# A written order for the last four FFN tiles, and another order of loads, transposes and products in the opening

### What is the reference?

```python
def attn(query, key, value, pos, mask):          # key = value = context
    q = (query @ Wq).reshape(nb, S, 32, 128); k, v = (key @ Wk), (value @ Wv)   # 8 KV heads
    q, k = rope(q, pos), rope(k, pos)
    scores = q @ k.T / sqrt(128)
    scores = where(mask == 0, -1e9, scores)
    return (softmax(scores) @ v).reshape(nb, S, 32 * 128) @ Wo

def ffn(x):
    routing = softmax(x @ gate_w.T, axis=1)      # 8 experts
    return (x * (routing @ in_scale)) @ sign(weight).T * (routing @ out_scale) + bias

x = x + attn(layernorm(x), ctx, ctx, pos, mask)  # x: (32, 64, 512) f32
x = x + ffn(layernorm(x))
```

### What does the change do?

At the end, the loop of ten staggered steps goes. Each engine has a written list, `last_tiles`. TensorE does the four output products on end, then the transposes, logits, routing transposes, scales and products of the four tiles in a hand-made order, the products of a tile split into those on the high part and those on the low part. VectorE makes the low parts of the last two tiles' scaled inputs, and adds the last tile's residual; GpSimd did both. In the opening, positions are loaded as 16 rows of 128 instead of 128 columns, worked on in rows, and transposed by TensorE into a PSUM bank; GpSimd splits the low parts of K's and V's weights between the gathers of the rope table; the transposes of the gathered rows come behind those of x instead of ahead of V's first products; TensorE does 4 and 6 products on the identity instead of 8 and 12; and the loads of x and context are dealt to the two queues otherwise.

```diff
-        pos_i = sb("pos_i", [P, TILES], I32)
-        pos_f, pos_w = sb("pos_f", [P, TILES]), sb("pos_w", [P, TILES])
+        pos_i, pos_f = msk[0:TILES, 0, :], sb("pos_f", [P, TILES])
+        pos_r, pos_w = rows[0:TILES, 0:P], rows[0:TILES, P:2 * P]
...
-        V_BANK, FIRST_V_BANK = [chunk[1], o_ps[0]], [chunk[0], o_ps[1]]
+        V_BANK, FIRST_V_BANK = [chunk[1], o_ps[0]], [chunk[0], sc_ps]
...
-        ROWS_BANK, SGN_BANK, GATE_BANK = [tr_ps, o_ps[0]], [o_ps[0], sc_ps, tr_ps, aux], o_ps[1]
+        ROWS_BANK, SGN_BANK, GATE_BANK = [o_ps[0], o_ps[1]], [o_ps[0], sc_ps, tr_ps, aux], o_ps[1]
...
-        def run_slots(eng, slot, last_step, newest_first=False):
+        def run_slots(eng, slot, last_tiles):
             for q in range(QT):
                 quarter(eng, slot, q, q > 0, q < QT - 1)
             slot(last_attention)
-            last_slot = Slot(QT, 1, False, False)
-            for turn in range(PAIRS + LAST_STEPS - 1):
-                tiles = [p for p in range(PAIRS) if 0 <= turn - p < LAST_STEPS]
-                if newest_first or turn < PAIRS:
-                    tiles.reverse()
-                else:
-                    tiles.sort(key=lambda p: turn - p == PRODUCT_STEP)
-                for p in tiles:
-                    last_step(last_slot, turn - p, p)
+            last_tiles(Slot(QT, 1, False, False))
...
-                        for p in range(2):
+                        for p in (1, 3):
                             sp.dma_start(acc[:, p, :], row_of(x_t, p)).then_inc(x_first_in[p], 16)
...
+                sp.wait_ge(pos1, 1)
...
-            for p in range(2):
+            for p in (0, 2):
                 sp.dma_start(c_first[:, p, :], row_of(ctx_t, p)).then_inc(c_first_in[p], 16)
...
+                split_lo(s, 4)
                 rope_sum(s, 0)
-                split_lo(s, 4)
...
-            def last_step(s, step, p):
-                f, place, b = last_tile(p)
-                if step == 0 and p == 0:
-                    wait_alone(pool, roped, SLOTS * KQ)
-                    nc.gpsimd.memset(swp[:, 0, :], 0.0).then_inc(route_ok, 1)
-                if step == 0:
-                    f_root(f, b)
-                if step == 4 and p == 0:
-                    pool.wait_ge(fn_ok, TILES)
-                    add_bias(*last_tile(0)[:2])
-                    add_bias(*last_tile(1)[:2])
-                if step == 5:
-                    xs_lo_split(f, b)
-                    if p < 2:
-                        add_bias(*last_tile(p + 2)[:2])
-                if step == 8:
-                    add_residual(f, place, b)
+            def last_tiles(s):
+                f0, f1, f2, f3 = (last_tile(p) for p in range(PAIRS))
+                wait_alone(pool, roped, SLOTS * KQ)
+                nc.gpsimd.memset(swp[:, 0, :], 0.0).then_inc(route_ok, 1)
+                f_root(f0[0], f0[2])
+                add_bias(f0[0], f0[1])
+                f_root(f1[0], f1[2])
+                add_bias(f1[0], f1[1])
+                f_root(f2[0], f2[2])
+                f_root(f3[0], f3[2])
+                xs_lo_split(f0[0], f0[2])
+                xs_lo_split(f1[0], f1[2])
+                add_bias(f2[0], f2[1])
+                add_bias(f3[0], f3[1])
+                pool.wait_ge(biased, TILES)
+                add_residual(*f0)
+                add_residual(*f1)
+                add_residual(*f2)
...
-                split_lo(first, 1)
-                pool.wait_ge(consts, 1)
-                pool.wait_ge(x_st3, PAIRS)
-                nc.gpsimd.tensor_tensor(s_rstd[:, :], s_var[:, :], half[:, :], ALU.pow).then_inc(x_st4, PAIRS)
-                split_lo(first, 2)
+                    if p == 2:
+                        split_lo(first, 1)
+                        split_lo(first, 2)
+                        pool.wait_ge(consts, 1)
+                        pool.wait_ge(x_st3, PAIRS)
+                        nc.gpsimd.tensor_tensor(s_rstd[:, :], s_var[:, :], half[:, :], ALU.pow).then_inc(x_st4, PAIRS)
                 split_lo(first, 3)
                 wait_alone(pool, rows_tr, PAIRS)
...
-                act.wait_ge(y_ok, f + 1)
+                if b is at_end[PAIRS - 1]:
+                    act.wait_ge(y_ok_end, 1)
+                else:
+                    act.wait_ge(y_ok, f + 1)
                 nc.scalar.dma_start(row_of(out_t, f), b.y).then_inc(out_done, 16)
...
-            def last_step(s, step, p):
-                f, _, b = last_tile(p)
-                if step == 0 and p == 1:
-                    out_hi(last_attention, 2)
-                    out_hi(last_attention, 3)
-                piece = [None, f_transposed, router_exp, route_hi, xs_split, out_scales, None, None, None, store][step]
-                if piece:
-                    piece(f, b)
+            def last_tiles(s):
+                tiles = [(f, b) for f, _, b in (last_tile(p) for p in range(PAIRS))]
+                t0, t1, t2, t3 = tiles
+                out_hi(last_attention, 2)
+                out_hi(last_attention, 3)
+                f_transposed(*t0)
+                f_transposed(*t1)
+                f_transposed(*t2)
+                router_exp(*t0)
+                router_exp(*t1)
+                route_hi(*t0)
+                f_transposed(*t3)
+                router_exp(*t2)
+                route_hi(*t1)
+                xs_split(*t0)
+                out_scales(*t0)
+                route_hi(*t2)
+                router_exp(*t3)
+                xs_split(*t1)
+                route_hi(*t3)
+                out_scales(*t1)
+                out_scales(*t2)
+                xs_split(*t2)
+                out_scales(*t3)
+                xs_split(*t3)
+                for f, b in tiles:
+                    store(f, b)
...
+                split_hi(first_slot, 3)
+                for p in range(PAIRS):
+                    act.wait_ge(x_tr, p + 1)
+                    copy(xT_hi[:, :, bass.ts(p, P)], by_chunk(X_BANK[p])).then_inc(x_hi, 1)
                 for i in range(PAIRS // 2):
                     act.wait_ge(rows_tr, 2 * i + 2)
                     scaled(cosT[:, bass.ts(i, 2 * P)], ROWS_BANK[i][:, 0:2 * P])
                     scaled(sinT[:, bass.ts(i, 2 * P)], ROWS_BANK[i][:, 2 * P:4 * P]).then_inc(rope_ok, 2)
-                split_hi(first_slot, 3)
                 v_hi_split(first_slot, 0)
-                for p in range(PAIRS):
-                    act.wait_ge(x_tr, p + 1)
-                    copy(xT_hi[:, :, bass.ts(p, P)], by_chunk(X_BANK[p])).then_inc(x_hi, 1)
                 v_hi_split(first_slot, 1)
-            nc.scalar.dma_start(pos_i[:, :], pos.rearrange("(n b) s -> (b s) n", b=2),
-                                allow_slow_non_contiguous=True).then_inc(pos_in, 16)
-            for p in (2, 3):
+            nc.scalar.dma_start(pos_i, pos.rearrange("(n b) s -> n (b s)", b=2)).then_inc(pos_in, 16)
+            for p in (1, 3):
                 nc.scalar.dma_start(c_first[:, p, :], row_of(ctx_t, p)).then_inc(c_first_in[p], 16)
-            for p in (2, 3):
+            for p in (0, 2):
                 nc.scalar.dma_start(acc[:, p, :], row_of(x_t, p)).then_inc(x_first_in[p], 16)
...
-            def last_step(s, step, p):
-                f, place, b = last_tile(p)
-                if step == 0:
+            def last_tiles(s):
+                t0, t1, t2, t3 = (last_tile(p) for p in range(PAIRS))
+                def add_and_stats(tile, p):
                     add_out(s, p)
                     dve.wait_ge(added, (s.U - 2) * PAIRS + p + 1)
-                    f_stats(f, place, b)
-                    if p == 0:
-                        out_lo(last_attention, 2)
-                        out_lo(last_attention, 3)
-                        dve.wait_ge(route_ok, 1)
-                    f_norm(f, place, b)
-                if step == 2:
-                    router_max(f, b)
-                    routing(f, b)
-                if step == 3:
-                    route_lo(f, b)
-                if step == 4:
-                    scale_in(f, b)
-                if step == 7:
-                    finish(f, b)
+                    f_stats(*tile)
+                def xs_lo_here(tile):
+                    f, _, b = tile
+                    dve.wait_ge(xs_h, f + 1)
+                    nc.vector.tensor_tensor(b.xs_lo, b.tile_T, b.xs_hi.bitcast(F32), ALU.subtract).then_inc(xs_l_end, 1)
+                add_and_stats(t0, 0)
+                out_lo(last_attention, 2)
+                out_lo(last_attention, 3)
+                dve.wait_ge(route_ok, 1)
+                f_norm(*t0)
+                add_and_stats(t1, 1)
+                add_out(s, 2)
+                f_norm(*t1)
+                dve.wait_ge(added, (s.U - 2) * PAIRS + 3)
+                f_stats(*t2)
+                add_out(s, 3)
+                f_norm(*t2)
+                dve.wait_ge(added, (s.U - 2) * PAIRS + 4)
+                f_stats(*t3)
+                router_max(t0[0], t0[2])
+                router_max(t1[0], t1[2])
```

(135 more changed lines are left out.)

### Where does the old version spend its time?

How to read it: one execution, slowest core, us unless ns; L and a number is a source line. 1 busy time by engine, 2 the same in 40 slices (tenths; PEclk the granted TensorE clock), 3 DMA queues, 4 the chain that set the end, 5 groups by cost and what they waited for, 6 DMA issues and landing times.

```text
span 1154.6 us, 22903 instructions
## 1 busy us (share of the span) xinstructions
PE 1137.1 (98%) x7932; PEld 959.8 (83%) x7932; DVE 812.0 (70%) x1359; ACT 535.4 (46%) x1736; POOL 709.0 (61%) x589
## 2 busy tenths in 40 slices
PE   8999999999999999999999999999999999999996
PEld 8878888888888888888888888888888888888775
DVE  5876876667677676777777676676767766766664
ACT  3654453544445355353554444444443454444432
POOL 5755676655567565666655667555666656676425
PEclk9999999999999999999999999999999999999997
DMA  8333442233323133343332232243232222223200
GB/s 232 110 88 99 113 132 82 83 100 88 97 79 105 55 99 91 99 121 94 112 87 66 84 100 91 75 122 89 76 107 83 74 73 82 83 73 94 71 2 37
DMA packets 136371, 105.29 MB, mean 91 GB/s; under 512 B 12712, under 2 KB 111016, under 8 KB 136288
## 3 DMA queue, kind: packets, MB, share of 16 engines
q1 hardware_dynamic: 128848, 93.72, 28.1%
q10 hardware_dynamic: 6672, 8.40, 2.4%
q0 software_dynamic: 768, 2.10, 0.6%
HBM read 100.00 MB, written 4.19 MB: 90 GB/s over the span
## 4 chain that ended last, share of the span: by engine, by line
PE 91%; DVE 4%; issue 2%; ACT 1%; POOL 1%; DMA 1%; ACTq 0%; POOLq 0%; DVEq 0%
PE chunk L1181 22%; PE chunk L1183 21%; PE chunk L1182 21%; PE duo_ps L1245 6%; PE duo_ps L1170 3%; PE o_ps L1268 2%; PE aux L1170 2%; PE duo_ps L1268 1%; PE chunk L1225 1%; DVE swp L910 1%; PE o_ps L1227 1%; PE o_ps L1225 1%; PE o_ps L1226 1%; PE chunk L1227 1%; PE chunk L1226 1%
## 5 line engine op out<-in xcount | busy, mean ns | idle before, releaser
L455 POOL TENSOR_TENSOR w_lo<-raw,w_hi 128x512 fp32r<-128x512 f32 x192 | 247.8, 1304 | 303.3 <-ACT w_hi L591 303.1
L910 DVE TENSOR_TENSOR swp<-chunk,sinT 64x512 f32<-64x512 f32 x320 | 220.3, 688 | 65.0 <-PE chunk L1183 31.4
L591 ACT ACTIVATE w_hi<-raw 128x512 fp32r<-128x512 f32 x192 | 116.4, 629 | 279.0 <-PE chunk L1183 202.7
L1181 PE MATMUL chunk<-xT_hi,w_hi 128*128 128x512 f32 x512 | 206.7, 404 | 0.0
L1183 PE MATMUL chunk<-xT_hi,w_lo 128*128 128x512 f32 x512 | 200.3, 391 | 0.0
L1182 PE MATMUL chunk<-xT_lo,w_hi 128*128 128x512 f32 x512 | 199.7, 390 | 0.0
L1181 PE MATMUL chunk<-wo_hi,oT_hi 128*128 128x512 f32 x496 | 197.0, 397 | 1.2 <-DVE oT_lo L844 1.2
L1183 PE MATMUL chunk<-wo_hi,oT_lo 128*128 128x512 f32 x496 | 193.6, 390 | 0.0
L1182 PE MATMUL chunk<-wo_lo,oT_hi 128*128 128x512 f32 x496 | 193.3, 390 | 0.0
L462 POOL TENSOR_TENSOR qT<-qT,swp 128x512 f32<-128x512 f32 x128 | 165.3, 1303 | 39.7 <-DVE qT L912 39.7
L628 ACT ACTIVATE probs<-scores,neg_max 128x64 f32<-128x64 f32 x512 | 170.5, 336 | 40.8 <-DVE neg_max L866 40.7
(11 more groups left out here) (260 smaller groups left out, 2055.5 us busy)
## 6 DMA issues: line engine op xcount, KB each, us to landing
raw<-in_L_xattn_Wq SPq DMA_DIRECT2D x128, 256.0 KB, 2.8
raw<-in_L_xattn_Wo SPq DMA_DIRECT2D x128, 256.0 KB, 2.7
raw<-in_L_xattn_Wk SPq DMA_DIRECT2D x32, 256.0 KB, 2.9
raw<-in_L_xattn_Wv SPq DMA_DIRECT2D x32, 256.0 KB, 3.1
acc<-in_x ACTq DMA_DIRECT2D x14, 256.0 KB, 2.7
x_tile<-in_x SPq DMA_DIRECT2D x12, 256.0 KB, 2.9
c_tile<-in_ctx SPq DMA_DIRECT2D x12, 256.0 KB, 3.1
result<-y ACTq DMA_DIRECT2D x12, 256.0 KB, 2.0
```

The lines of the kernel that those rows point to most:

```text
L455: nc.gpsimd.tensor_tensor(lo, raw[:, r, :], hi.bitcast(F32), ALU.subtract).then_inc(wsplit_lo, 1)
L591: return nc.scalar.activation(dst, src, ACT.Copy)
L910: last = nc.vector.tensor_tensor(swp[to, k, :], bank[of, :], sinT[to, here], ALU.mult)
L1181: nc.tensor.matmul(bank, a_hi, b_hi, start=i == 0, stop=False)
```

### How long did it take before?

| | us |
|---|---|
| median of 3 runs | 1156.3 (1155.65 to 1156.32) |
| the profiled execution's own time | 1156.45 |
| its span | 1154.6 |
| TensorE busy | 1137.1 (98%) |
| VectorE / ScalarE / GpSimd busy | 812.0 / 535.4 / 709.0 |
| first real projection product begins | 14.43 |
| last output product of the attention begins | 1125.43 |

### What did the forecast say?

The middle was taken as bound by TensorE and untouched, so only the two edges could pay: 1156.3 - 6.7 (end) - 1.6 (opening) = 1148.0 us, range 1144.0 to 1152.0.

### Did it help?

Change in run time: -0.32%.

The changed kernel takes 1151.8 us, the median of five runs (1150.6 to 1154.9), against 1155.8 us before (1155.6 to 1156.3): 4.0 us less, a ratio of 0.9968 with a 95% interval of 0.9957 to 0.9979. It is faster by more than 0.2%, but by a little less than half of the 8.3 us that were forecast. Its runs lie further apart than those of before (1150.6, 1150.7 and 1151.8, then 1154.2 and 1154.9 us), and the profiled one is the run of 1154.2 us, with a span of 1151.7 us against 1154.6.

The account below looks back on a forecast made before the run.

Parts of the forecast that it names:

- TensorE's idle products end 2 us earlier and K's projection follows: Opening: of 12 idle products, run as 24 instructions over 4.13 us, six end about 2 us earlier; K's projection follows.
- This carries through, less 0.4 us; the opening gives 1.6 us: Opening: V's weights, x's norm and saturated loads eat part; 1.6 us reaches the end, as TensorE has no slack between.
- The end gives 6.7 us: Last tiles: 2.5 us off the stall, 3.5 us from the higher clock, 0.7 us from VectorE's residual add.
- the 2.3 us put on their order: End: output products run on end, so the last tile's norm no longer waits for transposes and logits, some 2.3 us.
- The stall was put at 2.5 us saved: End: TensorE starves during layernorm and routing of the last tiles, standing 3.53 us before the first input scales; 2.5 us saved.
- The clock was to give 3.5 us back: End, 1130 to about 1143 us: 10.5 us of low-level work would cost half at high level; 3.5 of 5 us gained.
- VectorE's add in place of GpSimd's gives 0.7 us: Behind the last product: VectorE's residual add near 0.7 us replaces GpSimd's 1.26 after 0.27 idle; 0.7 us gained.
- The strongest way to slower: fixed lists make one engine hold up TensorE, both edges at half clock, about 1159 us: Both edges: VectorE, waiting in its list, holds up TensorE; fewer idle products keep the clock up; about 1159 us; slower 0.03.

### Why was the prediction wrong: the opening's forecast gain was a loss?

**Main cause.** The end of the change alone took 6.5 us off (1150.0 against 1156.5 us), the opening alone put about 2 us on (1158.2 us, ratio 1.0018, interval 1.0008 to 1.0027), and both together came out at 4.0 us off. The opening loses because GpSimd, which works its list in order, issues the fourth gather of rope rows behind two low parts of V's weights and the root of the variances, at 14.93 us; before the change it was issued at 12.60. It lands 6.76 us after its issue. TensorE needs it for transposes that stand ahead of V's second products, stops for 2.74 us, and in that stop, in the profiled run, the granted clock falls from 1.00 to 0.50. With the fourth gather issued ahead of the low parts, at 10.89 us, and nothing else altered, the kernel took 1148.8 us (ratio 0.9929 to the kernel before, where the full change has 0.9968, a difference of 4.5 us), the stop was gone, the clock stayed at 1.00, and the first Q projection began 4.1 us earlier in the trace; 1.2 us more came at the end of that trace, where nothing was altered.

**"TensorE's idle products end 2 us earlier and K's projection follows": right, and more.** It began at 9.22 us instead of 14.43, and 2.1 of these 5.2 us are the fewer idle products: from the first of them to K's projection it took 1.8 us instead of 3.9. Part of that is the clock, at its half level during most of the old ones: in the trace with the end of the change alone the same 24 instructions took 2.84 us instead of 4.13. The other 3.1 us, which the forecast did not have, are the context's transposes, done that much earlier. The transposed load of positions is the likely reason: from issue to landing it took 2.3 us, where the load with positions in columns took 4.9, and the gathers, which need the positions, and the context loads behind it on the same queue came earlier. The Trainium skill, "DMA: Bandwidth & Descriptors", at "Why small descriptors are slow (HBM only)", says that each packet carries a fixed cost; the two landing times agree, and so does the count of packets under 512 bytes in the first 25 us, 1496 instead of 3533, though other loads moved as well and no run here changed the positions' layout alone.

**"This carries through, less 0.4 us; the opening gives 1.6 us": this step failed.** The sum took the first projection's earlier start for an earlier start of all that comes after, with a small discount for V's weights, x's norm and full DMA engines. What decides is when TensorE can run through without a stop, and that is set by the last of four inputs: context, V's weights, normalised x and the gathered rows. With the gather issued early, K's projection began 2.5 us later than with the full change (11.73 against 9.22) and the first Q projection 4.1 us earlier (24.09 against 28.16). The unaltered old opening shows it too: in the trace with the end of the change alone K's projection began 1.8 us earlier than in the trace before, and the first Q projection only 0.9 us, as TensorE waited 0.7 us for the gathered rows. The diff showed two operations of 1.28 us each and the root put ahead of the last gather, with waits for weights and x's statistics inside them, and the row transposes left ahead of V's second products; none of this was priced. The term was forecast at -1.6 us and measured at about +2. Whether the 1.6 us were to be had is not clear of noise: with the gather issued early, the new opening is 1.2 us better than the old one by the medians (1148.8 against 1150.0 us, both with the new end), but the ranges overlap, and in their two traces the first Q projection is 0.7 us earlier.

**"The end gives 6.7 us": near in the total, wrong in its parts.** It gave 5.4 us in the traces (37.8 us instead of 43.2 from the last head group's output products on), and 6.5 us by the medians with the end alone, where the trace puts 0.75 us to an opening that ran quicker without being altered. The four output products on end took 12.2 us instead of 14.3, so the 2.3 us put on their order were 2.1. The stall was put at 2.5 us saved; TensorE's waits fell from 4.2 us to 0.2, so 4.0 were. The clock was to give 3.5 us back. Adding up the busy time at the half level gives about 11.6 us before and 10.2 after, and half of the difference, about 0.7 us, is what came back. One part was 1.5 us too small and the other 2.8 too large, so that the total came near is in part luck. The forecast took the clock's fall for a result of TensorE's waits, but after the change it falls at 1130 us although TensorE is busy for 3.75 of the 4 us before it. Those 4 us hold small work, 33 instructions, transposes and products of 8 columns; why the clock falls on it, no run here tells.

**"VectorE's add in place of GpSimd's gives 0.7 us": right.** From the end of the last product to the end of the span it took 4.65 us before and 4.0 after; the add took 0.69 us where GpSimd's took 1.26.

**"The strongest way to slower: fixed lists make one engine hold up TensorE, both edges at half clock, about 1159 us": half of it came.** It is the opening's story, with GpSimd as the engine and not VectorE, and the opening alone took 1158.2 us; that this lies near 1159 is chance, as the 1159 counted both edges. At the end no engine held TensorE up, though the clock fell there too. The fewer idle products were not the reason for the clock in the opening: with the same number of them and the gather issued early it stayed at 1.00.

**What stays open.** The runs of the full change fall in two groups 3 us apart, with a mean granted clock of 0.995 to 0.997 in the three faster and 0.992 in the two slower, one of which is the profiled one. The trace with the opening alone has the clock back 2.5 us earlier than the trace of the full change after the same stop, so part of the spread can come from there. The mean clocks allow an estimate. The profiled run has 18.2 us at the half level, 6.8 in the opening and 11.4 from 1130 us on, which makes 0.992; a mean of 0.997 leaves room for only some 7 us in all, so in two of the faster runs the fall in the opening must have been short or absent. With the opening alone, three of the ten runs have a mean of 0.994, which the end nearly uses up by itself (15.1 us in the trace), and they took 1157.5 to 1158.3 us, still more than the 1156.5 before. By this estimate the opening loses even where the clock stays up, and how the loss divides between the stop and the clock stays open. The Trainium skill, "TensorE: Matmul & The Clock Gate", at "What's actually happening", says that the half rate is the default and activity releases it; the rows agree in so far as all drops here read 0.50 and begin in or right behind stretches in which TensorE stood still or did small products. That the gathers take 5.9 to 6.8 us from issue to landing while the DMA engines show a busy share near 1 looks like queueing behind weights and FFN constants; it wasn't isolated.

### What carries over to other kernels?

When an opening is reordered, follow each input of the bottleneck engine back to its issue and take the last one, not the first; a load issued by a compute engine is only as early as the work written ahead of it in that engine's list. A gather needs its issue moved first, since it is short (0.95 to 1.28 us of GpSimd) and its landing long (6.8 us). And a late input that feeds several engines isn't repaired by moving one of its readers: with V's second products moved ahead of the row transposes 1.7 us came back, not clear of noise, where the early issue returned 4.5. Last, compare more than one trace of an opening: unaltered, it put the first Q projection at 25.64 us in one and at 24.77 in another.

### What did the runs show of the hardware that was not expected?

The granted clock fell to 0.50 in all four traces with the new end, between 1126 and 1130 us, with no wait of TensorE's over 0.2 us listed from 1115 us on, as it did before the change in a stall of 3.5 us. It stayed there for about 10 us in three of them and for 7.0 us in the fourth, whose end is the same code and took 36.6 us instead of 37.8. After the stop in the opening, V's second products took 0.21 us each at the half level and 0.12 at the full one, and the level lasted 6.8 us in one trace (to 27.5 us) and 3.4 us in another (to 25.0 us) of the same opening.
